# A decayed-attention and MXFP4 feed-forward layer: codes ahead of the next scales in each round, the first half's attention products between projection rounds, and a new order of the main list

## The chip, the cores and the metric

One core of a Trainium2 chip runs the whole layer in one launch. The metric is the time of one execution in microseconds (us) on the device. Its engines are named PE (TensorE), DVE (VectorE), ACT (ScalarE), POOL (GpSimd) and SP (SyncE, which only issues DMAs here). Each runs its own list of instructions in order, and they meet only at semaphores.

## What is computed

```python
# x: (2, 1024, 512).  xn = layernorm(x)
# attention: H = 16 heads of K = V = 32
q = xn @ Wq.T * K**-0.5;  k = xn @ Wk.T;  v = xn @ Wv.T;  g = log_sigmoid(xn @ Wg.T)
def step(S, (qt, kt, vt, gt)):               # along the 1024 positions
    S = S * exp(gt)[..., None] + kt[..., None] * vt[..., None, :]
    return S, einsum('bhk,bhkv->bhv', qt, S)
attn = layernorm(y, gamma, beta) @ Wo.T
# feed-forward: weights quantised to MXFP4 in blocks of 32 along the contraction
# (a power of two as scale, codes 0, .5, 1, 1.5, 2, 3, 4, 6 with a sign), F = 2048
ffn = gelu(xn @ dequant(up) + up_bias) @ dequant(down) + down_bias
out = x + attn + ffn
```

## The kernel before

The positions are cut into G = 4 groups g of 512 tokens (256 of each of the two sequences). The 512 features are DT = 4 blocks dt of 128, in two halves hf (dt 0 and 1, dt 2 and 3). After some 22 us of loading and the first layer norm there are two phases.

**The projection rounds (r = 0 to 15).** Round r projects group ORDER[r // 4] (2, 3, 0, 1) and block r % 4 onto m = 0 to 3 (gate, key, query, value), 12 matmuls of 512 columns for each m. ACT takes m = 0 to 2 out of PSUM (`projected`) and DVE takes m = 3 (`v_transposed`, line 643). PE may start m = 3 of round r + 1 only when DVE has taken m = 3 of round r out (line 901). Group 0, the first that the attention needs, is projected in rounds 8 to 11. Groups 1 to 3 are written to DRAM and come back later (`load_set`, 4 MB each). Beside this, one of 16 slices of the feed-forward weights is quantised in each round, in a chain over four engines: DVE finds the scales of slice i (lines 776 to 806), POOL multiplies (`scaled`, line 445), ACT takes the absolute value and the sign (lines 499 and 502), DVE makes the codes (lines 785 to 819), PE transposes them (`quantised_back`), ACT copies them out. `quantise(r + 1)` on DVE interleaves the scales of slice r + 1 with the codes of slice r. In rounds 1, 5 and 9 DVE also does the statistics and the normalising of the next group of x (lines 618 to 633), POOL then its low halves (line 434), and in the last round of a group PE transposes them (`halves_T`, line 892) after each m. For group 0, half 0, DVE does `decays` after round 12, `in_block` after round 13 and `rest_of_chain` after round 14.

**The main list (`MAIN`, made by `schedule`).** The large units are `up` (8 matmuls of 512 columns), `dn` (8) and `W` (output projection, 12): 144 of them, called ticks here and numbered from 0. Behind each large unit the list puts small parts of the attention, as many as a rate says: 2 for each tick up to the first layer norm (`LN`), 1.4 from there on. The small parts are 32 by 32 matmuls, in PARTS pieces for each (g, dt): `Ad` 2 (weights inside blocks of 8), `Al` 4 (levels 8 and 16), `U` 2 (states of the chunks) and `Y` 4 (outputs). Each part is 32 matmuls in the code and 64 matmul records with 64 weight loads in the trace, since the operands are float32. For each half DVE has a chain: `D` (decays, lines 669 to 673), `I` (`in_block`, lines 684 to 689, with two reciprocals), then `R` (levels, doublings, whole chunk, transposed keys), which release `Ad`, `Al` and `U`. `Ad` and `Al` results are merged into A by DVE (lines 728, 736, 740). `S` (`states`, lines 750 and 751) carries the states along the chunks, 16 instructions in a row, and releases `Y`. After all Y of a group come `yT` (transposes), `LN` on DVE, `lo` on POOL and `hT` (transposes) on PE, and then W.

Every small unit's result goes into one of two PSUM banks, gla0 and gla1, in turn: `turn` makes PE wait until the unit two places earlier in `BANK_TURN` has been taken out. The first two wait for the end of all projections, with `v_out` among them. All engines go through the same list, so the place of an item in it also sets the order of work on DVE, ACT and POOL. The main list's first items are up(0,0), then Ad of (0, 0).

## Time and profile before

| | us |
|---|---|
| median of three runs (lowest, highest) | 729.79 (724.34, 733.8) |
| the profiled execution | 731.82 |
| its span, first to last instruction | 730.0 |
| PE busy | 623.0 (85%) |
| DVE busy | 472.7 (65%) |
| ACT busy | 230.3 (32%) |
| POOL busy | 190.9 (26%) |
| mean granted TensorE clock | 0.96 |

A busy PE need not be a PE at its peak. In the views, "issue" is idle time for which no releaser is seen. A wait that sits on a separate instruction ahead of a small unit (`wait_apart`) is shown under that name too, so such a time has to be set against the other engines' rows. Times in a row are the start and then the duration, both us.

### The profile page before, as it was taken

Reading aid. Unit: us, or ns where it says so; the run is one execution under the profiler, and the core shown is the slowest. Engines: PE = TensorE matmul, PEld = TensorE weight load, DVE = VectorE, ACT = ScalarE, POOL = GpSimd, SP = SyncE. Lnnn points to the kernel's source line nnn. Section 1 sums busy time; section 2 is a strip of 40 time slices with the busy share of each in tenths; the row PEclk is TensorE's granted clock in tenths of the full one; section 3 lists DMA queues with packets and bytes.
Section 4 is the critical chain, followed back from the end, with each engine's and each line's share of the span. In section 5 each row is a group of like instructions: output and inputs, shape, how many; then the busy total and the mean of one; then the engine's idle time right before and its main releaser. Section 6 shows DMA issues by size and latency. Waiting matters only on the chain.

```text
span 730.0 us, 31355 instructions
## 1 busy us (share of the span) xinstructions
PE 623.0 (85%) x14667; PEld 344.2 (47%) x14728; DVE 472.7 (65%) x737; ACT 230.3 (32%) x320; POOL 190.9 (26%) x150
## 2 busy tenths in 40 slices
PE   0798999999994788878679999869899988999887
PEld 0344445444442454545345555535555544555443
DVE  5689889697995739573928929644955881822131
ACT  3636635446331132213122222321222323133241
POOL 1129242152111012112521122340122152111153
PEclk9999999999996789999989999979999998999999
DMA  9543634411314300000711000440100020100011
GB/s 275 180 170 116 226 149 174 145 58 59 144 58 168 124 4 5 4 4 23 266 64 63 4 4 4 183 167 21 45 4 5 3 62 2 62 4 5 4 44 72
DMA packets 33329, 57.95 MB, mean 79 GB/s; under 512 B 4784, under 2 KB 13104, under 8 KB 32176
## 3 DMA queue, kind: packets, MB, share of 16 engines
q1 hardware_dynamic: 29792, 55.65, 21.8%
q8 instruction: 115, 1.88, 1.0%
q10 hardware_dynamic: 3408, 0.31, 0.4%
q14 instruction: 14, 0.11, 0.1%
HBM read 37.07 MB, written 18.87 MB: 77 GB/s over the span
## 4 chain that ended last, share of the span: by engine, by line
PE 70%; DVE 13%; issue 11%; POOL 2%; ACT 2%; DMA 1%; DVEq 0%; SPq 0%; POOLq 0%
PE gla L959 18%; PE two L917 16%; PE acc L929 15%; PE gla L905 7%; PE acc L941 6%; PE two L905 4%; PE gla L892 2%; DVE nat L629 1%; DVE st L618 1%; POOL hid L445 1%; DVE qm L815 1%; PE gla L1011 1%; DVE qblk L776 1%; ACT X L490 1%; PE acc L892 1%
## 5 line engine op out<-in xcount | busy, mean ns | idle before, releaser
L473 POOL TENSOR_TENSOR hh<-hid,hh 128x512 f16<-128x512 f32 x64 | 77.4, 1209 | 362.0 <-ACT hh L584 362.0
L917 PE MATMUL two<-X,wup 128*128 128x512 f16 x512 | 128.8, 396 | 5.9 <-issue 5.9
L929 PE MATMUL acc<-wdn,hh 128*128 128x512 bf16 x451 | 113.9, 394 | 11.3 <-issue 11.0
L905 PE MATMUL two<-X,wT 128*128 128x512 f16 x384 | 87.6, 384 | 7.5 <-ACT X L490 4.7
L905 PE MATMUL gla<-X,wT 128*128 128x512 f16 x384 | 89.5, 384 | 3.6 <-ACT set L526 2.0
L584 ACT ACTIVATE hh<-hid 128x512 f16<-128x512 f32 x64 | 40.3, 630 | 163.9 <-PE acc L929 163.9
L577 ACT ACTIVATE hid<-two,bup 128x512 f32<-128x512 f32 x64 | 44.0, 688 | 148.1 <-PE two L917 148.1
L917 PEld LDWEIGHTS two<-X,wup 128*128 128x128 bf16 x512 | 46.8, 100 | 58.4 <-issue 13.1
L929 PEld LDWEIGHTS acc<-wdn,hh 128*128 128x128 f16 x512 | 46.7, 100 | 55.3 <-issue 10.0
L905 PEld LDWEIGHTS two<-X,wT 128*128 128x128 f16 x384 | 37.4, 99 | 53.6 <-ACT X L490 3.9
L959 PE MATMUL gla<-Q,K 32*32 32x16 f32 x4096 | 46.9, 181 | 15.7 <-issue 15.3
L445 POOL TENSOR_TENSOR hid<-ynT,qblk 128x1024 f32<-128x1024 f32 x16 | 31.8, 1990 | 106.2 <-DVE qblk L806 106.2
L905 PEld LDWEIGHTS gla<-X,wT 128*128 128x128 f16 x384 | 36.8, 99 | 47.4 <-issue 4.8
L959 PEld LDWEIGHTS gla<-Q,K 32*32 32x32 f32 x4096 | 41.0, 106 | 37.0 <-issue 36.7
L618 DVE BATCH_NORM_STATS2 st<-nat 128x6 f32<-128x512 f32 x32 | 21.4, 669 | 34.6 <-ACT nat L601 34.6
L434 POOL TENSOR_TENSOR hl<-nat,hl 128x512 f16<-128x512 f32 x28 | 41.5, 1503 | 8.7 <-DVE hl L633 8.7
L941 PE MATMUL acc<-woT,ynT 128*128 128x512 f16 x192 | 43.7, 380 | 0.0
L750 DVE TENSOR_TENSOR Stmp<-S,wT 128x128 f32<-128x128 f32 x32 | 10.2, 318 | 47.4 <-ACT S L589 46.4
L499 ACT ACTIVATE ynT<-hid 128x1024 bf16<-128x1024 bf16 x16 | 16.9, 1054 | 62.2 <-POOL hid L445 62.2
L736 DVE COPY_PREDICATED A<-msk,gla 128x256 f32<-128x256 uint8 x16 | 6.8, 425 | 44.0 <-PE gla L959 43.9
L815 DVE TENSOR_TENSOR qm<-qm,ynT 128x1024 bf16<-128x1024 bf16 x16 | 34.9, 2182 | 0.6
L959 PE MATMUL gla<-Qd,Kd 32*32 32x32 f32 x2048 | 24.5, 198 | 12.3 <-DVE hl L643 8.8
(129 smaller groups left out, 928.5 us busy)
## 6 DMA issues: line engine op xcount, KB each, us to landing
qkav_far<-set SPq DMA_DIRECT2D x8, 1024.0 KB, 5.0
wT<-qkav_far SPq DMA_DIRECT2D x8, 1024.0 KB, 10.9
nat<-in_L_attn_x_dram SPq DMA_DIRECT2D x8, 512.0 KB, 6.6
ynT<-in_L_ffn_up_kernel_dram SPq DMA_DIRECT2D x8, 512.0 KB, 3.6
ynT<-n_L_ffn_down_kernel_dram SPq DMA_DIRECT2D x8, 512.0 KB, 3.4
set<-qkav_far SPq DMA_DIRECT2D x4, 1024.0 KB, 9.9
nat<-in_L_attn_x_dram SPq DMA_DIRECT2D x16, 256.0 KB, 3.2
out_dram<-nat SPq DMA_DIRECT2D x16, 256.0 KB, 2.4
```

Of the source, the lines that this page charges most:

```text
L434: nc.gpsimd.tensor_tensor(hl[:, j, 1, :], nat[:, j, :], hl[:, j, 0, :], ALU.subtract).then_inc(ln_lo, 1)
L445: nc.gpsimd.tensor_tensor(qy.rearrange("p (n b) -> p n b", b=QB), qst.rearrange("p (n b) -> p n b", b=QB), qblk[:, 1, :].unsqueeze(2).to_b ...
L473: nc.gpsimd.tensor_tensor(hh[:, n % 2, 1, :], hid[:, n % 2, :], hh[:, n % 2, 0, :], ALU.subtract).then_inc(h_lo, 1)
L577: nc.scalar.activation(hid[:, n % 2, :], two[n % 2][:], ACT.Gelu_apprx_tanh, bias=bup[:, i:i + 1]).then_inc(h_f, 1)
L584: nc.scalar.activation(hh[:, n % 2, 0, :], hid[:, n % 2, :], ACT.Copy).then_inc(h_hi, 1)
L618: chain.mark(nc.vector.bn_stats(st[:, j, :], nat[:, j, :]))
L815: link(nc.vector.tensor_tensor(m, m, qsmall, ALU.add))
L905: last = nc.tensor.matmul(proj_bank[m][:], w[:, a, :], X[o % 2][:, b, t, :], start=(t == 0 and (a, b) == (0, 0)), stop=(t == DT - 1 and a ...
L917: last = nc.tensor.matmul(two[f % 2][:], wup[:, t, f * P:(f + 1) * P], X[g % 2][:, b, t, :], start=(t == 0 and b == 0), stop=(t == DT - 1 ...
L929: last = nc.tensor.matmul(acc[j][:], hh[:, f % 2, b, j * P:(j + 1) * P], wdn[:, f, :], start=(f == 0 and b == 0), stop=(f == FT - 1 and b ...
L941: nc.tensor.matmul(acc[j][:], ynT[:, a, t, j * P:(j + 1) * P], woT[:, b, t, :], start=False, stop=False)
L959: last = nc.tensor.matmul(dst[r], lhsT[r], rhs[r], start=start, stop=stop)
```

## The change

**Rounds.** On DVE `quantise(r + 1)` is split into `codes_of(r)` and, after it, `scales_of(r + 1)`. On ACT, `quantise(r)` now stands in round r, after `projected(r, 0)`; before it was `quantise(r + 1)`, after `projected(r, 1)`. On POOL `scaled(r + 1)` goes ahead of `scale_of`. The transposes of the next group's x start one place earlier (after m = 3 of the third round of a group) and so end after m = 2 of the fourth.

**Early products.** DVE does group 0, half 0 ahead of `v_transposed` of each round: `decays` in round 10, `in_block` in 11, the levels in 12, the rest of the chain and the two `Ad` merges in 13, the `Al` merges in 14, `decays` of half 1 in 15. PE does `Ad` of (0, 0) and (0, 1) in round 13, `Al` in 14 and `U` in 15, 16 parts in all, in the PSUM banks acc0 and acc2. The states of (0, half 0) follow round 15.

**Main list.** 176 parts in place of 192. The rate is 1.4 from the start. `R` is cut into `R1` (levels) and `R2` (the rest). In each group all Ad, Al and U of the second half now come before the first Y, both `S` are done by then, and the chain of the next group's half 0 (`D`, `I`, `R1`) is worked on ahead. `I` of a second half comes after both `Al` merges of the first. `LN` stands at tick 26 (27 before) for group 0 and 133 (132 before) for group 3, `hT` at 31 (32 before) and 137 and 138 (136 and 137 before).

```diff
-FIRST_RATE, RATE = 2, 1.4
+FIRST_RATE, RATE = 1.4, 1.4
...
-    queue = pieces("Ad", 0, 0)
-    for n, (g, hf) in enumerate(HALVES):
...
+    queue = [("I", 0, 1, 0), ("R1", 0, 1, 0), ("gap", 2, 0, 0)] + pieces("Y", 0, 0)
+    for g in range(G):
+        more = g + 1 < G
+        first = pieces("Ad", g, 1)
+        queue += first[:2] + [("R1", g, 1, 0)] + first[2:] + [("R2", g, 1, 0)] if g else first + [("R2", g, 1, 0)]
+        queue += [("S", g, 0, 0)] if g else []
+        queue += [("D", g + 1, 0, 0)] if more else []
+        queue += pieces("Al", g, 1)
+        queue += [("I", g + 1, 0, 0)] if more and g else []
+        queue += pieces("U", g, 1) + [("S", g, 1, 0)]
+        queue += [("I", g + 1, 0, 0)] if more and not g else []
+        queue += [("R1", g + 1, 0, 0)] if more else []
+        queue += pieces("Y", g, 0) if g else [("gap", STATES_GAP, 0, 0)]
+        queue += pieces("Y", g, 1)
+        queue += [("carry", g, 0, 0), ("carry", g, 1, 0)] if more else []
+        queue += [("yT", g, j, 0) for j in range(NT)] + [("LN", g, 0, 0)]
+        if more:
+            queue += pieces("Ad", g + 1, 0) + [("R2", g + 1, 0, 0), ("D", g + 1, 1, 0)]
+            queue += pieces("Al", g + 1, 0) + [("I", g + 1, 1, 0)]
+            queue += pieces("U", g + 1, 0)
...
+EARLY = [(kind, 0, dt) for kind in ("Ad", "Al", "U") for dt in range(2)]
...
+            if (kind, g, i) in EARLY:
+                return acc[2 * i]
... ACT, in round r
                 projected(r, 0)
-                projected(r, 1)
...
-                quantise(r + 1)
+                if r:
+                    quantise(r)
...
+                projected(r, 1)
                 projected(r, 2)
... DVE, in round r
+                codes_of(r)
+                scales_of(r + 1)
                 if r % DT == 1 and r // DT + 1 < G:
...
-                quantise(r + 1)
+                if r == 10:
+                    decays(0, 0)
+                if r == 11:
+                    in_block(0, 0)
+                if r == 12:
+                    levels_of_chain(0, 0)
+                if r == 13:
+                    rest_of_chain(0, 0)
+                    for t in range(2):
+                        weights_out_in_block(0, t)
+                if r == 14:
+                    for t in range(2):
+                        weights_out_levels(0, t)
+                if r == 15:
+                    decays(0, 1)
                 v_transposed(r)
+                if r == 15:
+                    states(0, 0)
... PE, after m of round r
+                    j = (dt - 2) * 4 + m - 3
+                    if o + 1 < G and 0 <= j < NT:
...
+                        halves_T(o + 1, j, x_bank[j % 2])
+                    if r == 13 and m < 2:
+                        for part in range(PARTS["Ad"]):
+                            weights_in_block(0, m, part)
+                    if r == 14 and m >= 2:
+                        for part in range(PARTS["Al"]):
+                            weights_levels(0, m - 2, part)
+                    if r == 15 and m >= 2:
+                        for part in range(PARTS["U"]):
+                            chunk_states(0, m - 2, part)
```

## Rows read from the trace of the kernel before

**Rows 1.** The page, granted clock in tenths, 40 slices of 18.25 us.
```profile
PEclk9999999999996789999989999979999998999999
```

**Rows 2.** Timeline of PE in the rounds; idle before and releaser in brackets.
```profile
58.61 1.97 PE L905 MATMUL gla<-X,wT 128*128 128x512 f16 x5 [1.97 <-ACT set L526]
...
79.79 5.35 PE L905 MATMUL two<-X,wT 128*128 128x512 f16 x24 [1.12 <-ACT X L490]
...
183.68 5.34 PE L905 MATMUL two<-X,wT 128*128 128x512 f16 x24
...
194.49 5.34 PE L905 MATMUL two<-X,wT 128*128 128x512 f16 x24
...
212.15 3.19 PE L905 MATMUL gla<-X,wT 128*128 128x512 f16 x14 [1.51 <-ACT nat L526]
```

**Rows 3.** Timeline of PE, the first small unit of the main list.
```profile
228.05 1.93 PE L959 MATMUL gla<-Qd,Kd 32*32 32x32 f32 x128 [8.83 <-DVE hl L643]
```

**Rows 4.** Windows: stretch, its us, PE, PEld, DVE, ACT, POOL busy, clock, DMA share, GB/s.
```profile
217.34:341.61 124.27, 94.36 (x3562) 56.42 (x3574) 76.35 (x113) 26.96 (x42) 17.20 (x14) 0.90 0.13 46
278.53:316.88 38.35, 31.55 (x1356) 19.62 (x1361) 26.06 (x37) 8.98 (x14) 6.22 (x5) 1.00 0.02 5
394.74:459.12 64.38, 60.25 (x2150) 35.23 (x2161) 48.43 (x67) 17.61 (x28) 13.37 (x11) 1.00 0.03 10
508.06:579.45 71.39, 65.58 (x2357) 38.42 (x2368) 52.75 (x73) 18.93 (x30) 14.89 (x12) 1.00 0.06 19
```

**Rows 5.** The chain that ended last, in order of time, main list.
```profile
229.99 3.36 PE two L917 x8
...
363.96 5.57 issue
...
403.10 1.83 PE two L917 x8
```

**Rows 6.** Timeline of DVE, rounds 9 and 12 to 15.
```profile
137.99 0.65 DVE L618 BATCH_NORM_STATS2 st<-nat 128x6 f32<-128x512 f32 x1
...
146.16 1.21 DVE L776 TENSOR_REDUCE qblk<-ynT 128x32 f32<-128x1024 f32 x1
...
184.52 0.65 DVE L669 TENSOR_SCALAR set<-set 128x1024 f32<-128x1024 f32 x1
...
188.33 1.22 DVE L776 TENSOR_REDUCE qblk<-ynT 128x32 f32<-128x1024 f32 x1
...
191.22 2.28 DVE L815 TENSOR_TENSOR qm<-qm,ynT 128x1024 bf16<-128x1024 bf16 x1
...
196.04 3.31 DVE L684 RECIPROCAL Qd<-suf 128x512 f32<-128x512 f32 x1
...
204.96 1.21 DVE L776 TENSOR_REDUCE qblk<-ynT 128x32 f32<-128x1024 f32 x1
...
212.66 0.65 DVE L656 TENSOR_TENSOR suf<-suf,set 128x512 f32<-128x512 f32 x1
...
222.94 0.38 DVE L785 TENSOR_SCALAR qm<-ynT 128x1024 bf16<-128x1024 bf16 x1
...
224.50 0.69 DVE L815 TENSOR_TENSOR qm<-qm,ynT 128x1024 bf16<-128x1024 bf16 x1
...
227.09 0.71 DVE L643 STREAM_TRANSPOSE hl<-gla 128x512 f32<-128x512 f32 x1
```

**Rows 7.** Timelines of POOL and of ACT, round 13.
```profile
190.96 2.00 POOL L445 TENSOR_TENSOR hid<-ynT,qblk 128x1024 f32<-128x1024 f32 x1 [13.68 <-DVE qblk L806]
...
192.99 1.06 ACT L499 ACTIVATE ynT<-hid 128x1024 bf16<-128x1024 bf16 x1 [3.33 <-POOL hid L445]
```

**Rows 8.** The chain that ended last between 471 and 484 us.
```profile
475.80 4.06 issue
```

**Rows 9.** Timeline of DVE around the first hT.
```profile
354.38 3.35 DVE L684 RECIPROCAL Qd<-suf 128x512 f32<-128x512 f32 x1
...
368.47 0.42 DVE L736 COPY_PREDICATED A<-msk,gla 128x256 f32<-128x256 uint8 x1
```

More of the change, by code:

```diff
@@ L60 @@
 PARTS = {"Ad": 2, "Al": 4, "U": 2, "Y": 4}
-HALVES = [(g, hf) for g in range(G) for hf in range(2)]
-FIRST_RATE, RATE = 2, 1.4
+FIRST_RATE, RATE = 1.4, 1.4
 STATES_GAP, NORM_GAP = 3, 4
@@ L526, in projected, with states_out @@
                 nc.scalar.activation(target(o, dt)[:, m, :], proj_bank[m][:], func, scale=scale).then_inc(proj_out, 1)
+            def states_out(g, i):
+                act.wait_ge(u_mm, 4 * g + i + 1)
+                if g and i % 2 == 0:
+                    act.wait_ge(carry, 2 * (g - 1) + i // 2 + 1)
+                nc.scalar.activation(S[:, i, :, 1:, :], bank_of("U", g, i)[:].rearrange("p (b c v) -> p b c v", b=B, c=CB),
+                                     ACT.Copy).then_inc(u_out, 1)
             act.dma_start(Q8[:, 0, 0:64], masks).then_inc(c_in, 16)
@@ L547, in _ @@
                 o, dt = r // DT, r % DT
+                n = o + 1
                 projected(r, 0)
-                projected(r, 1)
-                if o + 1 < G and dt == 3:
-                    n = o + 1
+                if n < G and dt == 3:
                     if n >= 2:
                         act.wait_ge(X_far[n % 2], 16)
-                    for j in range(NT):
-                        transposed(n, X[n % 2], j, x_bank[j % 2])
-                quantise(r + 1)
+                    transposed(n, X[n % 2], 0, x_bank[0])
+                if r:
+                    quantise(r)
+                if n < G and dt == 3:
+                    transposed(n, X[n % 2], 1, x_bank[1])
+                projected(r, 1)
+                if n < G and dt == 3:
+                    transposed(n, X[n % 2], 2, x_bank[0])
                 projected(r, 2)
+                if n < G and dt == 3:
+                    transposed(n, X[n % 2], 3, x_bank[1])
                 if r < LATE:
@@ new lines, in codes_of @@
+            def codes_of(n):
+                m = qm[:, n % 2, :]
+                bits = m.bitcast(U16)
+                dve.wait_ge(q_abs, n + 1)
+                if n >= 2:
+                    dve.wait_ge(q_TT, n - 1)
+                clamped = chain.mark(nc.vector.tensor_scalar(m, qabs, 2.0, 12.0, ALU.max, ALU.min))
+                nc.vector.tensor_scalar(qsmall, qabs, 2.0, SMALL_TO_INTEGER, ALU.min, ALU.add).then_inc(q_m, 1)
+                dve.wait_ge(dve_step, clamped)
+                link(nc.vector.tensor_scalar(bits, bits, 32.0, None, ALU.add))
+                link(nc.vector.tensor_scalar(bits, bits, 0xFFC0, None, ALU.bitwise_and))
+                scl = qblk[:, 2 + n % 2, :].bitcast(BF16).rearrange("p (n two) -> p n two", two=2)[:, :, 1:2]
+                dve.wait_ge(q_m, n + 1)
+                link(nc.vector.tensor_tensor(m, m, qsmall, ALU.add))
+                link(nc.vector.scalar_tensor_tensor(blk(m), blk(m), -130.0, scl.to_broadcast([P, QW // QB, QB]),
+                                                    ALU.add, ALU.mult))
+                dve.wait_ge(q_sign, n + 1)
+                nc.vector.tensor_tensor(m, m, qsign[:, n % 2, :], ALU.mult).then_inc(q_code, 1)
@@ L841, in _ @@
                 low_halves(m, 1)
-            quantise(0)
+            scales_of(0)
             for r in range(ROUNDS):
+                codes_of(r)
+                scales_of(r + 1)
                 if r % DT == 1 and r // DT + 1 < G:
@@ L847, in _ @@
                     normalise(n)
-                quantise(r + 1)
-                v_transposed(r)
-                if r == 12:
-                    decays(0, 0)
-                if r == 13:
-                    in_block(0, 0)
-                if r == 14:
-                    rest_of_chain(0, 0)
+                if r == 10:
[9 more added lines that the diff above has]
+                if r == 14:
+                    for t in range(2):
+                        weights_out_levels(0, t)
+                if r == 15:
+                    decays(0, 1)
+                v_transposed(r)
+                if r == 15:
+                    states(0, 0)
                 if r == 1:
@@ L927, in down @@
                         pe.wait_ge(comb, 4 * (g - 1) + j + 1)
+                    if f == 0 and g == 0 and j in (0, 2):
+                        pe.wait_ge(u_out, j // 2 + 1)
                     for b in range(2):
```

112 lines of the change are left out of this document (30 added, 82 removed).

## The prediction

> **What bounds the kernel now.** I read the granted clock first [rows 1]: full nearly everywhere, but lower in slices 13 to 15 (slice 13 begins at 219 us), 21 and 27. Something starves PE just after the projection rounds. The chain that ended last lies on PE for most of its length, so PE's own list has to be laid out in time.
>
> In the rounds PE is close to full: from one round to the next it takes 10.81 us where nothing waits [rows 2]. Four kinds of idle time stand out: 1.97 us in round 2, 1.12 us after the last transposes of a group (three times, one row shown) and 1.51 us in round 15 [rows 2]. The rounds end at about 217.3 us. After one `up`, PE stands for 8.83 us, until DVE has done its last `v_transposed`, which is queued behind the whole chain of group 0, half 0 [rows 3, 6]. Then the clock is down, and an `up` takes 3.36 us in place of 1.83 [rows 5].
>
> Ticks 0 to 26 take 124.3 us [rows 4]. A large unit costs 1.83 us (an `up`; a `dn` costs the same with its short wait) [rows 5]. In two stretches at rate 1.4, 22 ticks with 31 parts and 24 ticks with 34 parts, the small parts therefore cost (64.4 - 40.3) / 31 = 0.78 and (71.4 - 43.9) / 34 = 0.81 us each; I take 0.79. At rate 2, 10 ticks with 20 parts give (38.35 - 18.3) / 20 = 1.00 [rows 4]. So in ticks 0 to 26 the work at the price of the sparse stretches is 27 x 1.83 + 52 x 0.79 + 3.0 (four yT, two transposed slices) = 93.5 us. The other 31 us are the 8.8 of standing, 6 for the slow clock (two `up` and two `dn` at about 1.5 more each), and some 16 for the dense list and for waits on DVE, whose reciprocals (3.3 us each) stand ahead of its short merges. The same happens at the first `hT`: PE stands 5.57 us while DVE does `I` from 354.38 on and merges `Al` only at 368.47 [rows 5, 9].
>
> **Rounds, taken away.** `quantise` on ACT no longer holds up the copies of m = 1 and 2, and the last transpose has an m of work behind it: 1.97 + 3 x 1.12 + 1.51 = 6.8 us go.
>
> **Rounds, DVE.** Codes start when ACT has the absolute value, which follows `projected(r, 0)`: 2.6 (a quarter of a round) + 0.7 + 1.06 [rows 7], so 4.5 us into a round. Codes take 4.2 us clean (222.94 to 227.09) [rows 6]. In round 13 one of them took 2.28 in place of 0.69 while POOL ran for 2.00 [rows 6, 7]. Ahead of the scales, codes run before POOL is released. I count 1.6 us of such slowing for other work that lies behind the scales, and 6.0 for codes under the low halves in round 10. Scales alone: 1.2 + three small ones = 1.8. `v_transposed` 0.7. A plain round needs 4.5 + 4.2 + 1.8 + 0.7 = 11.2 us, and PE needs the result only when it comes to m = 3 of the next round, three m of 2.6 and a transposed slice of 0.4 later, 10.8 + 8.2 = 19.0 us after the round's start: no wait. In rounds 10 and 11 each transpose of x adds 0.45.
>
> With t = 0 at the start of round 9: statistics add 8.2 (137.99 to 146.16), so DVE ends round 9 at 19.4 and PE waits 0.4; round 5 likewise. Round 10: 19.4 + 6.0 + 1.8 + 3.8 (`decays`, 184.52 to 188.33) + 1.6 + 0.7 = 33.3. PE wants it at 32.0 and waits 1.3. Round 11: + 4.2 + 1.8 + 8.9 (`in_block`, 196.04 to 204.96) + 0.7 = 48.9. PE wants it at 44.1 and waits 4.8. Round 12: levels are about half of the 10.3 from 212.66 to 222.94, so + 4.2 + 1.8 + 5.3 + 1.6 + 0.7 = 62.5, wanted at 62.3. Round 13: the rest 5.1 and the first `Ad` merge end at 75.9, and `Al` on PE wants it at 73.3: 2.6 [rows 6]. Together 0.8 + 1.3 + 4.8 + 0.2 + 2.6 = 9.7 us of new waits. The slow clock behind the longest of them I put at 1.5, one unit as in [rows 5].
>
> **Rounds, PE.** 16 parts move in. Bounds 0.79 (sparse) and 1.00 (dense) [rows 4]: 12.6 to 16.0. Al comes in bursts, Ad and U between full groups of 12 matmuls, so I take 13.2. Rounds: -6.8 + 9.7 + 1.5 + 13.2 = **+17.6**; they end at 234.9.
>
> **Main list, ticks 0 to 26.** 33 parts are left: 49.4 + 33 x 0.79 = 26.1, + 3.0, so 78.5. The first Y waits for the states, 16 x 0.33 us after the end of `U`, against three `up`: 0.3. The 4 MB load starts at the end of the rounds; in a later one PE stood 4.06 us in the middle of a unit [rows 8]. Bounds 0 and 4.1, I take 2.0, as few parts stand here. 80.8 against 124.3: **-43.5**. DVE has about 53 us of work in these 81, and each chain is done one or more ticks before PE asks for it; the last, `S` of half 1, comes about with its Y at tick 20.
>
> **The rest.** Three parts more than before lie behind tick 27: +2.4. At the first `hT` the `Al` merge stands behind `R2` and `D` (9 us) and no longer behind `D` and `I`: 5.57 becomes 2.0, and the slow clock (1.5) goes. Groups 1 and 2 gain 1.0 and 0.7. `I` of a second half starts later, after the `Al` merge: 10 us are left until its Ad is asked for, and it takes 9 to 11 with the merge: +2 over groups 1 and 2. Sum: **-2.4**. The tail is the same chain one tick later and one tick shorter: 0.
>
> 730.0 + 17.6 - 43.5 - 2.4 = 701.7, so **702**. The span (730.0) and the median (729.79) agree, so the number stands for the median too.
>
> **Two rules weighed.** The 4.06 us in [rows 8] lie between two matmuls of one `up`, where the code has no wait, so I read them and part of the 1.00 as instructions that came late. The Trainium skill (Runtime: NRT & Kernel Launch, Instruction fetch mechanics) says that instructions come in blocks of 16 KiB and that the cost of crossing into the next is mostly hidden. By it the 2.0 would be nil and the early parts 12.6, and the time 699. The row speaks against it. For codes under POOL, the Trainium skill (SBUF — State Buffer, SBUF: two separate sides) says that DVE and GpSimd share a port pair as an exclusive lock, so that one waits for the whole of the other. By it each overlap costs 2.0 in place of 1.6, over two places (rounds 10 and 12) about 0.6 more. The row lies a little below.
>
> **Rivals.**
> *The list is no better than its density.* If PE still waits for DVE in the main list as now, only the 8.8 and the slow clock go, and of the 16 us of dense list and waits all but the 2.3 I still charge come back: 702 + 13.6 = 716. For it: DVE's work is not smaller. Against: DVE is busy 76.35 of 124.27 us there, and reciprocals no longer precede merges.
> *DVE holds the rounds longer.* Codes in rounds 11 to 14 at 6.0 in place of 4.2 and each chain step slowed: some 10 us more before PE, 712. For it: these rounds have no slack on DVE. Against: POOL is idle when codes start.
> *The change does not move the end of the standing* (slower). PE works strictly in order, so an early product that waits holds every projection behind it. If each of the six insertions exposes as much as the longest such wait in the main list, 5.57 us [rows 5], that is 33 us in place of the 2.6 counted: 702 + 31 = 733, slower than before. It decides from 5.1 us each (28 / 6 + 0.4). Against: I find only one of the six waiting.
> *More than expected.* If the waits in rounds 10 to 13 are hidden (DVE's work 10 us less late) and nothing is lost under the load, 702 - 12 = 690.
>
> **Chances and range.** Forecast, 692 to 711: 0.60. More: 0.10. DVE holds the rounds (711 to 715): 0.10. List no better (715 to 722): 0.14. Slower side, around 733: 0.06. With 688 to 720 less than 2 in 10 is left out. A measurement of this kernel tells about 2% from no change, that is below 715.2 or above 744.4: faster 0.80, same 0.17, slower 0.03.
>
> **What would show it.** Rounds end at 235, not 217. PE's wait for `v_transposed` in round 12 is 3 to 7 us, and one of 2 to 3 us ahead of `Al` in round 14. No 8.83 us after the first `up`, and no slow clock there. Tick 27 begins at 316 (341.6 before). L815 falls from 2.28 us to near 0.7, as codes come before POOL. A gap of about 2 us stays at the first `hT`. I am wrong if ticks 0 to 26 take over 95 us, or if the rounds end after 245.

## The result, and the profile after

The changed kernel takes 723.18 us (median of 20 runs, 718.67 to 729.87), the kernel before on the same chip 729.57 (20 runs, 723.29 to 735.53): a ratio of 0.9918, interval [0.9895, 0.9941]. The profiled execution has a span of 722.4 us against 730.0. So it is a little faster, by about 0.8%, where 702 was forecast. The measured time lies above the whole range of 688 to 720.

The page after, its line for PE and the granted clock in tenths:

```profile
PE 635.0 (88%) x14728; PEld 346.4 (48%) x14728; DVE 461.5 (64%) x736; ACT 230.9 (32%) x320; POOL 189.4 (26%) x150
...
PEclk9999998999998879989999999999999989999999
```

The stretch of low clock of [rows 1] is still there, in slices 13 to 15 of 18.06 us, around the rounds' end and the first `Y`; slice 7 (from 108 us) and slice 18 (from 307 us) are new, and each begins at a wait shown below. Three windows cut the span as the prediction did: rounds, ticks 0 to 26, rest (columns as in [rows 4]):

```profile
22.00:239.81 217.81, 202.22 (x2009) 100.63 (x2009) 175.28 (x286) 91.43 (x117) 59.95 (x37) 0.95 0.34 118
239.81:334.44 94.63, 80.61 (x2367) 45.88 (x2361) 57.46 (x86) 28.55 (x43) 16.27 (x14) 0.89 0.17 59
334.44:722.40 387.96, 348.55 (x10334) 196.59 (x10328) 215.31 (x340) 101.57 (x152) 110.46 (x90) 0.97 0.15 52
```

The rounds of the kernel before, by the same view:

```profile
22.00:217.34 195.34, 185.56 (x985) 88.57 (x986) 167.66 (x261) 91.82 (x117) 62.47 (x37) 0.98 0.37 131
```

The sum of the prediction, term by term, against these cuts:

| | before | predicted | after | off by |
|---|---|---|---|---|
| rounds end | 217.3 | 234.9 (+17.6) | 239.8 (+22.5) | +4.9 |
| ticks 0 to 26 | 124.3 | 80.8 (-43.5) | 94.6 (-29.7) | +13.8 |
| rest | 388.4 | 386.0 (-2.4) | 388.0 (-0.4) | +2.0 |
| span | 730.0 | 701.7 | 722.4 | +20.7 |

Timeline of PE after, from the rounds into the main list (idle time before, and its releaser, in brackets):

```profile
108.63 3.59 PE L914 MATMUL gla<-X,wT 128*128 128x512 f16 x8 [4.69 <-DVE set L655]
...
171.04 0.62 PE L901 MATMUL acc<-idh,hl 128*128 128x128 f16 x8 [2.05 <-ACT X L491]
171.50 4.44 PE L914 MATMUL gla<-X,wT 128*128 128x512 f16 x12
...
186.81 2.76 PE L914 MATMUL gla<-X,wT 128*128 128x512 f16 x12 [2.65 <-DVE set L655]
...
213.41 2.18 PE L972 MATMUL acc<-Q,K 32*32 32x16 f32 x146 [2.17 <-issue]
216.84 1.69 PE L972 MATMUL acc<-Q,K 32*32 32x16 f32 x110 [1.25 <-issue]
218.46 5.23 PE L914 MATMUL gla<-X,wT 128*128 128x512 f16 x12
...
247.65 0.33 PE L972 MATMUL gla<-A,set 32*32 32x32 f32 x8 [2.49 <-DVE S L765]
...
254.94 0.32 PE L972 MATMUL gla<-set,S 32*32 32x32 f32 x5 [4.55 <-issue]
255.19 3.59 PE L940 MATMUL acc<-wdn,hh 128*128 128x512 bf16 x8
```

Three things are to be seen. The 8.83 us of [rows 3] are gone. In the rounds the longest wait lies in round 6 (at 108.63), where no early product is near. And just behind the rounds PE stands twice for the first `Y`: 2.49 us for the states, and then 4.55 us five matmul records before the end of the third part, where the code has no wait; the `dn` behind it costs 3.59 in place of 1.83. The chain that ended last shows the same stop, and its twin in the second burst of `Y`, some 60 us on (a burst: several small parts in a row with no large unit between them):

```profile
247.65 2.73 PE gla L972 x143
250.38 4.55 issue
...
255.26 3.53 PE acc L940 x8
...
309.88 1.57 PE gla L972 x98
311.45 2.45 issue
...
314.76 3.53 PE acc L940 x8
```

**Where round 6's wait comes from.** Timelines of DVE, then of POOL, then of ACT, rounds 3 to 5 of the changed kernel:

```profile
69.02 6.67 DVE L803 TENSOR_SCALAR qm<-ynT 128x1024 bf16<-128x1024 bf16 x1 [2.56 <-ACT ynT L500]
...
84.48 0.43 DVE L803 TENSOR_SCALAR qm<-ynT 128x1024 bf16<-128x1024 bf16 x1 [2.56 <-ACT ynT L500]
```

```profile
67.86 4.07 POOL L461 TENSOR_TENSOR woT<-K,woT 128x2048 f16<-128x2048 f32 x1
71.87 1.80 POOL L464 MEMSET A<- 128x2048 f32 x1
73.61 1.80 POOL L466 MEMSET K<- 128x2048 f32 x1
81.45 1.91 POOL L447 TENSOR_TENSOR hid<-ynT,qblk 128x1024 f32<-128x1024 f32 x1 [6.04 <-DVE qblk L793]
90.67 1.91 POOL L447 TENSOR_TENSOR hid<-ynT,qblk 128x1024 f32<-128x1024 f32 x1 [7.31 <-DVE qblk L793]
```

```profile
83.39 1.06 ACT L500 ACTIVATE ynT<-hid 128x1024 bf16<-128x1024 bf16 x1 [6.06 <-POOL hid L447]
```

The first instruction of the codes takes 6.67 us, where it takes 0.43 beside an idle POOL; it starts while POOL works off a block of three instructions that prepare W and clear A and K (lines 461 to 466), and it ends at 75.7, just behind them (75.4). Then DVE is late and can't catch up, because the four engines now hand the slices on in a ring: POOL starts at 81.45, ACT at 83.39, the codes at 84.48, then codes 4.2 and scales 1.8, and POOL again at 90.67. That is 9.22 us for one slice, against a round of 10.8: only 1.6 us of the delay are made good in each round, while DVE itself stands for 2.56 us in each. The statistics of round 5 come on top, and PE waits 4.69 us.

The block as such is not new. In the kernel before it stood on the codes too, at another of their instructions:

```profile
66.47 4.99 DVE L816 SCALAR_TENSOR_TENSOR qm<-qm,qblk 128x1024 bf16<-128x1024 bf16 x1
71.49 0.69 DVE L819 TENSOR_TENSOR qm<-qm,qsign 128x1024 bf16<-128x1024 bf16 x1
```

L816 takes 1.23 elsewhere, so the block cost 3.8 us there and costs 6.2 now. L819 ran beside the first of the two clears (70.31 to 72.11) at its usual 0.69, so the clears did not hold every DVE instruction. And PE had no wait in round 6. New are the instruction that is caught and the ring that keeps the delay.

### The profile page after: what moved, and what is told of

It is laid out like the page before. It is cut to its first block, busy times and chain, and to the rows that moved or that the text cites. A ratio compares the mean times of both kernels' runs of the same rounds, so it can differ in the third digit from the quotient of the medians.

```text
span 722.4 us, 31412 instructions
## 1 busy us (share of the span) xinstructions
PE 635.0 (88%) x14728; PEld 346.4 (48%) x14728; DVE 461.5 (64%) x736; ACT 230.9 (32%) x320; POOL 189.4 (26%) x150
## 4 chain that ended last, share of the span: by engine, by line
PE 63%; DVE 23%; issue 8%; POOL 3%; ACT 2%; DMA 1%; DVEq 0%; SPq 0%; POOLq 0%; ACTq 0%
PE gla L972 16%; PE acc L940 15%; PE two L926 14%; PE gla L914 5%; PE acc L952 4%; PE two L914 4%; DVE qblk L788 2%; DVE qm L811 2%; DVE qm L803 2%; PE acc L972 2%; DVE st L630 1%; DVE Qd L696 1%; DVE Kd L697 1%; POOL hid L447 1%; PE gla L901 1%
## 5 line engine op out<-in xcount | busy, mean ns | idle before, releaser
L940 PE MATMUL acc<-wdn,hh 128*128 128x512 bf16 x512 | 130.2, 399 | 0.5 <-issue 0.4
L926 PE MATMUL two<-X,wup 128*128 128x512 f16 x512 | 123.2, 385 | 1.1 <-issue 1.1
L914 PE MATMUL gla<-X,wT 128*128 128x512 f16 x384 | 94.7, 400 | 7.4 <-DVE set L655 7.3
L972 PE MATMUL gla<-Q,K 32*32 32x16 f32 x3584 | 41.2, 181 | 16.8 <-issue 10.4
L972 PEld LDWEIGHTS gla<-Q,K 32*32 32x32 f32 x3584 | 35.9, 106 | 35.6 <-issue 35.3
L436 POOL TENSOR_TENSOR hl<-nat,hl 128x512 f16<-128x512 f32 x28 | 43.1, 1557 | 16.7 <-DVE hl L645 16.7
L803 DVE TENSOR_SCALAR qm<-ynT 128x1024 bf16<-128x1024 bf16 x16 | 14.4, 901 | 26.3 <-ACT ynT L500 26.3
L972 PE MATMUL gla<-A,set 32*32 32x32 f32 x1024 | 23.2, 203 | 6.5 <-DVE S L765 4.0
L878 DVE COPY S<-S 128x128 f32<-128x128 f32 x6 | 1.9, 318 | 41.9 <-PE gla L972 41.9
L972 PEld LDWEIGHTS gla<-A,set 32*32 32x32 f32 x1024 | 20.2, 112 | 16.6 <-issue 16.4
```

The source lines that it names most:

```text
L436: nc.gpsimd.tensor_tensor(hl[:, j, 1, :], nat[:, j, :], hl[:, j, 0, :], ALU.subtract).then_inc(ln_lo, 1)
L803: clamped = chain.mark(nc.vector.tensor_scalar(m, qabs, 2.0, 12.0, ALU.max, ALU.min))
L914: last = nc.tensor.matmul(proj_bank[m][:], w[:, a, :], X[o % 2][:, b, t, :], start=(t == 0 and (a, b) == (0, 0)), stop=(t == DT - 1 and a ...
L926: last = nc.tensor.matmul(two[f % 2][:], wup[:, t, f * P:(f + 1) * P], X[g % 2][:, b, t, :], start=(t == 0 and b == 0), stop=(t == DT - 1 ...
L940: last = nc.tensor.matmul(acc[j][:], hh[:, f % 2, b, j * P:(j + 1) * P], wdn[:, f, :], start=(f == 0 and b == 0), stop=(f == FT - 1 and b ...
L972: last = nc.tensor.matmul(dst[r], lhsT[r], rhs[r], start=start, stop=stop)
```

## The experiments

All ratios are to the kernel before on the same chip. "First `up`" is the time at which the rounds are over (217.3 before, 239.8 in the changed kernel).

**The rounds alone.** The reordered rounds are kept; the old list and the old chain of group 0 come back, with no early products.

```diff
-FIRST_RATE, RATE = 1.4, 1.4
+FIRST_RATE, RATE = 2, 1.4
-    queue = [("I", 0, 1, 0), ("R1", 0, 1, 0), ("gap", 2, 0, 0)] + pieces("Y", 0, 0)
+    queue = pieces("Ad", 0, 0)
...
-EARLY = [(kind, 0, dt) for kind in ("Ad", "Al", "U") for dt in range(2)]
+EARLY = []
```

> The changed order inside the rounds alone (codes ahead of the next scales, the ACT and POOL orders and the earlier transposes of x), with no early products, group 0's chain behind v_transposed as in the kernel before, and the old main list. My theory now: each round's quantising is a closed loop of DVE scales, POOL, ACT, DVE codes of 9.2 us, so a delay on DVE is worked off by only 1.6 us a round, and the delay that POOL's 7.7 us block causes in round 3 still stands when the statistics of round 5 come. So the 6.8 us taken away are given back by waits of 0.9, 4.7 and 2.0 us in rounds 3, 6 and 11: rounds end at 217 to 220 us, the 8.8 us of standing stay, and the time is 728 to 733. The prediction's account (DVE free at the start of each plain round) expects rounds that end at 211 and a time of 722 to 725.

737.34 us, ratio 1.0051 [1.0009, 1.0092], span 735.0; the first `up` at 215.9. The timeline of its PE:

```profile
108.73 3.53 PE L902 MATMUL gla<-X,wT 128*128 128x512 f16 x8 [4.70 <-DVE set L654]
...
229.03 1.93 PE L958 MATMUL gla<-Qd,Kd 32*32 32x32 f32 x128 [11.21 <-DVE hl L654]
```

The three waits that the expectation names are there (0.88, 4.70 and 1.73 us), the rounds' end and the time lie outside what it gives (217 to 220 and 728 to 733). The wait of round 6 is here too, so it belongs to the new order of the rounds and not to the early products. The rounds give 1.4 us of earlier end in place of the 6.8 that were taken away in the prediction, and PE stands 11.21 us in place of 8.83 before the first small unit, which starts 1 us later than before: alone, this part gives nothing.

**The list without early products.** The new list, with the 16 parts at its head and at rate 2.

```diff
-FIRST_RATE, RATE = 1.4, 1.4
+FIRST_RATE, RATE = 2, 1.4
-    queue = [("I", 0, 1, 0), ("R1", 0, 1, 0), ("gap", 2, 0, 0)] + pieces("Y", 0, 0)
+    queue = pieces("Ad", 0, 0) + [("D", 0, 1, 0)] + pieces("Al", 0, 0) + pieces("U", 0, 0)
+    queue += [("S", 0, 0, 0), ("I", 0, 1, 0), ("R1", 0, 1, 0), ("gap", 2, 0, 0)] + pieces("Y", 0, 0)
```

> The changed rounds and the new order of the list, but the 16 parts of group 0, half 0 are not made between projection rounds: they open the main list, at rate 2 until the first layer norm, with the chain for them behind v_transposed as in the kernel before. It is to be read against rounds_only, which has the same rounds and the old list (735.0 span, ratio 1.005). If the early products carry the gain, this stays within 4 us of rounds_only: 8.8 to 11 us of standing after the first up, a span of 731 to 737. If the order of the list carries it, the span is 718 to 725 and the ratio 0.99 or less.

737.59 us, ratio 1.0067 [1.0024, 1.011], span 737.7; PE stands 11.21 us before the first small unit, as in rounds_only. The new order of the list gives nothing by itself. Rate 2 belongs to this kernel: at 1.4 the list with the 16 parts doesn't close, the last `yT` and the last `LN` are left over behind the 144 large units. All the gain lies in the early products together with the sparser list that they allow: 722.4 against 737.7 us of span. The next run shows that the early products alone don't carry it.

**The early products with the old rate.** The changed kernel with its first stretch at rate 2, so that the same small parts stand closer together.

```diff
-FIRST_RATE, RATE = 1.4, 1.4
+FIRST_RATE, RATE = 2, 1.4
```

> The changed kernel with rate 2 up to the first layer norm, as the list before had, in place of 1.4. The same parts stand denser: the first layer norm comes at tick 19 and not 26, the last at 126. Theory (the sparse first part is a gain of its own, since at 2 parts a tick instructions arrive at 3.5 us per 256 and DVE's chains come late): the stretch up to the first layer norm costs 10 us or more above the price of its units, and the whole is 3 to 8 us slower than the changed kernel, 725 to 731. Rival (density does not matter, only the early products do): 720 to 724.

746.52 us, ratio 1.0206 [1.0161, 1.0251]: slower than the kernel before. Everything behind the rounds, as a window:

```profile
240.11:748.00 507.89, 427.93 (x12637) 245.92 (x12688) 283.19 (x426) 129.91 (x194) 132.14 (x104) 0.94 0.15 51
```

507.9 us against 482.6 (94.63 + 387.96) at 1.4; the granted clock is 0.94. The expectation of 3 to 8 us was far too low. With the early products but at rate 2 the kernel is also slower than list_no_early_b, which has neither (1.0206 and 1.0067): the gain needs both.

Density itself has only the smaller part of the 25 us. The list is denser up to tick 19 and then again at 1.4. ACT takes the `up` of tick 56 out at these times, first in the changed kernel and then in this one:

```profile
437.21 0.69 ACT L594 ACTIVATE hid<-two,bup 128x512 f32<-128x512 f32 x1 [2.36 <-PE two L926]
```

```profile
451.61 0.69 ACT L594 ACTIVATE hid<-two,bup 128x512 f32<-128x512 f32 x1 [2.48 <-PE two L926]
```

That is 14.4 us later, with some 10 parts more done, which are 8 us at 0.79: by tick 56 the dense head has cost about 6 us, by one profile of each kernel. The other 19 or so are lost behind it, where both lists have the rate 1.4 but `LN`, `W` and DVE's chains stand at other places. The longest waits there are 3.90 us at 455.71, inside a small part, 4.38 at 510.53, for DVE's `R1`, and 4.30 at 600.68, ahead of an `hT`.

**POOL's block in pieces.** The three instructions that stood in round 2's place are spread over rounds 6, 7, 8 and 10, each behind the codes of its round.

```diff
-                if r == 2:
+                if r in (6, 7):
                     pool.wait_ge(wo_hi, 1)
+                    pool.wait_ge(q_code, r + 2)
+                    ts = slice(2 * (r - 6), 2 * (r - 6) + 2)
...
+                if r == 8:
                     pool.wait_ge(row_mm, 1)
+                    pool.wait_ge(q_code, r + 2)
                     nc.gpsimd.memset(A[:], 0.0).then_inc(zeros, 1)
+                if r == 10:
+                    pool.wait_ge(wo_lo, 2)
+                    pool.wait_ge(q_code, r + 2)
                     nc.gpsimd.memset(K8_16[:], 0.0).then_inc(zeros, 1)
```

> The changed kernel, with POOL's 7.7 us block of round 2 (low half of the output weights, two clears) cut into four pieces in rounds 6, 7, 8 and 10, each behind the codes of its round. Theory: the 6.7 us codes instruction of round 3 goes back to 0.4, the 4.7 us wait of PE in round 6 and the 0.9 us in round 3 go, rounds end 4 to 6 us earlier (234 to 236), and the time is 717 to 719. Rival: the loop has no slack for the pieces either, so the wait moves to round 10 or 11 and the time stays within 2 us of 723.

721.31 us, ratio 0.9841 [0.9784, 0.9897], span 718.3; first `up` at 236.5. Its DVE, the same instruction as at 69.02 above, and its PE:

```profile
69.10 0.43 DVE L809 TENSOR_SCALAR qm<-ynT 128x1024 bf16<-128x1024 bf16 x1 [2.56 <-ACT ynT L506]
```

```profile
118.18 0.62 PE L907 MATMUL acc<-idh,hl 128*128 128x128 f16 x8 [1.74 <-ACT X L497]
...
152.22 2.76 PE L920 MATMUL gla<-X,wT 128*128 128x512 f16 x12 [1.00 <-DVE set L661]
...
182.96 4.06 PE L920 MATMUL gla<-X,wT 128*128 128x512 f16 x12 [4.96 <-DVE set L661]
```

6.67 became 0.43 and the wait of round 6 is gone. This shows the block as the cause of both, in the new order of the rounds. But the rounds gain only 3.3 us, since waits of 1.74 and 1.00 appear and the one of round 12 grows from 2.65 to 4.96: PE, no longer held in round 6, reaches `in_block`'s round sooner.

**That, and one of ACT's copies of x ahead of quantise.**

```diff
                     transposed(n, X[n % 2], 0, x_bank[0])
+                    transposed(n, X[n % 2], 1, x_bank[1])
                 if r:
                     quantise(r)
-                if n < G and dt == 3:
-                    transposed(n, X[n % 2], 1, x_bank[1])
```

> after_pool_pieces (718.3 span) and, on ACT, the copy of the second transposed tile of x ahead of the quantiser's in the last round of a group. Theory: PE's waits of 0.85, 1.74 and 2.04 us ahead of the last transposes of x are ACT standing at the quantiser's copy, which waits for POOL, with the copy of x behind it. They go, but in round 12 DVE is late anyway, so only two of the three are gained: rounds end 2 to 3 us earlier, at about 234, span 715.5 to 717. Rival: DVE sets the rounds' end, and nothing is gained: 718.

719.96 us, ratio 0.9802 [0.9765, 0.984], span 717.9. Of the waits behind ACT one of 0.59 is left, and three behind DVE have come or grown in their place (2.16 at 151.17, 1.87 at 165.80, and 5.12 at 181.90). The rounds end at 235.8, 0.7 earlier.

**The quantiser's old order.** The changed kernel, but DVE interleaves scales and codes again, with ACT (second part of the diff) and POOL as before.

```diff
-                codes_of(r)
-                scales_of(r + 1)
...
                     normalise(n)
+                quantise(r + 1)
...
-                if r:
-                    quantise(r)
                 projected(r, 1)
+                quantise(r + 1)
```

> The changed kernel with the quantiser's old order only: on DVE scales of slice r + 1 interleaved with codes of slice r, on ACT the absolute values one round ahead, on POOL scale_of first. Early products, transposes and main list as changed. Theory: POOL and ACT then have a whole round for a slice, the loop is open, and the 4.7 us wait in round 6 goes, while codes take some 3 us more a round under POOL, which the plain rounds hide: rounds end at 234 to 238 and the time is 717 to 722. The prediction's account, in which codes ahead of scales are what makes room for the early chain: rounds end at 243 or later, and the time is 726 or more.

720.97 us, ratio 0.9834 [0.9756, 0.9912], span 717.8; first `up` at 238.6. POOL's block stands where it stood, and yet PE has no wait in round 6: it takes the block and the ring together. The old order has waits of its own, behind ACT:

```profile
81.02 7.04 PE L932 MATMUL two<-X,wT 128*128 128x512 f16 x24 [3.33 <-ACT X L492]
...
177.55 7.04 PE L932 MATMUL two<-X,wT 128*128 128x512 f16 x24 [3.42 <-ACT X L492]
```

To compare the two orders on one chip, the changed kernel ran once more beside this one:

> The changed kernel itself, on the same chip as the two that follow, since the earlier variants were timed on other chips than it. Expected 722 to 724 us, ratio to the kernel before near 0.991.

> The changed kernel with the quantiser's old interleaved order, beside the changed kernel on one chip. Theory (the codes ahead of the scales are not needed, and cost as much as they give): 2 to 4 us less than the changed kernel, as the profiled spans had it (717.8 against 722.4). Rival (the difference in ratio came from the chip): within 1 us of it.

724.9 us, ratio 0.9883 [0.9835, 0.9932], against 721.05 us, ratio 0.985 [0.9812, 0.9887]. The intervals overlap, so the cost of the swap isn't proved; but codes ahead of the scales give nothing here that the early products need.

**The chain of group 0 behind `v_transposed`.** DVE takes m = 3 out first and only then does `decays`, `in_block` and so on.

```diff
+                v_transposed(r)
                 if r == 10:
                     decays(0, 0)
...
-                v_transposed(r)
```

> The changed kernel, with group 0's early chain on DVE in rounds 10 to 15 put behind v_transposed of the same round and no longer ahead of it. Theory: DVE stands for ACT for 2.6 to 3.5 us after v_transposed in plain rounds, and the chain fits there. The 2.65 us wait of PE in round 12 goes, the 2.17 us wait for the Ad merge ahead of Al in round 14 goes or shrinks, and the 4.7 us wait in round 6 stays: main list starts at 235 to 237 (239.8), span 718 to 720. Rival (the chain's length sets the end of the rounds wherever it stands): main list at 239 to 240, span 722.

730.1 us, ratio 0.9974 [0.9943, 1.0006], span 725.8, where 718 to 720 was expected. The 2.65 us of round 12 go as intended, but PE then stands for the chain itself:

```profile
213.54 2.17 PE L972 MATMUL acc<-Q,K 32*32 32x16 f32 x146 [7.54 <-issue]
...
250.29 0.33 PE L972 MATMUL gla<-A,set 32*32 32x32 f32 x8 [5.09 <-DVE S L765]
```

7.54 before `Al` in place of 2.17, and 5.09 before `Y` in place of 2.49. The order in the change is the better one: in rounds 10 to 14 PE waits for whatever DVE is given last. With pieces, T1 and a thinner head of the list it stays so, with the new quantiser and with the old:

> Codes ahead of scales as changed, with POOL's block in pieces, the second x copy ahead of the quantiser's, the chain behind v_transposed, and at most 2 parts a tick up to tick 26. Theory: the single effects add: rounds end at 231 to 234, one of the two instruction waits in ticks 2 to 22 goes: span 712 to 716, ratio to the kernel before 0.972 to 0.980. Rival: the effects overlap, since DVE's order serves one backlog only: 716 to 718.

> As new_order_all, but the quantiser in its old interleaved order on DVE, ACT and POOL. If codes ahead of scales are worth something once the other waits are gone, this is slower than new_order_all by 2 us or more (715 to 720). If an open chain is what counts, it is equal or up to 4 us faster (709 to 715).

726.53 us, ratio 0.9909 [0.9878, 0.994], and 723.72 us, ratio 0.9887 [0.985, 0.9924], with 7.65 and 5.10 us at the same two places in the first. Both missed what was expected of them (712 to 716, and 709 to 720), and neither reaches pieces_and_T1 (0.9802). The profiled execution of the first was also its fastest (719.96; the others 723 to 728), so its profile doesn't tell what its median lost.

**The stop inside the first Y.** Three runs ask what it is. First, half of the 4 MB load is held back until after the sixth `dn`:

```diff
-            load_set(1)
+            load_set(1, (0, 1))
+            sp.wait_ge(set_in[1], 32)
+            sp.wait_ge(dn_mm, 6)
+            load_set(1, (2, 3))
```

> The changed kernel, with the 4 MB load of group 1 at the end of the rounds cut in two: features 0 and 1 at once, features 2 and 3 only after dn(0, 5). Theory: the 4.56 us in the middle of the first Y part are instructions that arrive late behind that load, and the slow clock after it follows from them. With the load over by 247, they shrink to about 1 us: 5 us less in ticks 0 to 7, 1 to 2 of them given back near tick 13, span 717 to 719. Rival: the burst of three Y parts after a wait alone uses up the instructions at hand, whatever DMA does: the wait stays at 3 us or more and the span at 720 to 723.

726.16 us, ratio 0.9881 [0.9846, 0.9916]. The stop is 3.33 us here (chain, first line below) and 4.55 in the changed kernel. But in after_again, the changed kernel run once more, it is 3.77 (second line), and in five other runs with the same burst it is 3.86 to 5.00. So this run doesn't show what the load has of it. A stop of 2.24 us appears at 293.45, and the time as a whole is no better.

```profile
249.84 3.33 issue
```

```profile
252.09 3.77 issue
```

Second, no tick up to 26 may have more than two parts (the first rate is 1.5, so that `LN` stays at its tick):

```diff
-FIRST_RATE, RATE = 1.4, 1.4
+FIRST_RATE, RATE = 1.5, 1.4
...
-        todo = min(todo, 2) + rate
+        todo = min(todo, 0.9 if tick < 27 else 2) + rate
```

> The changed kernel, with at most 2 parts behind one tick up to tick 26 (the remainder is capped at 0.9 in place of 2) and a first rate of 1.5 in place of 1.4, so that the layer norms stand at the same ticks 26 and 133. Bursts of three Y parts (384 instructions with their weight loads) after a wait at ticks 2 and 20 are gone. Theory: the wait of 2.46 us inside the Y of tick 20 goes (the 1.55 for the states stays), the one inside tick 2 stays in part, since the load is still there: span 719 to 721. Rival: they are waits on another engine, and stay with their lengths: 722 to 724.

723.2 us, ratio 0.984 [0.9801, 0.988], span 721.7. The chain of this kernel:

```profile
247.40 1.28 PE gla L972 x80
...
248.84 1.67 PE acc L940 x7
250.51 0.57 PE gla L972 x43
251.08 3.20 issue
```

The stop has moved one tick on and is 3.20 us; the one at 311.45 is gone. Third, the first four Y parts, those of block 0, are left with one of their two products, 32 matmul records each in place of 64:

```diff
-                    tiles(dst, sets[g % 2][:, 3, dt, r], A[:, dt, c, :], True, False)
+                    if g or dt:
+                        tiles(dst, sets[g % 2][:, 3, dt, r], A[:, dt, c, :], True, False)
...
```

> The first four Y parts, those of (0, 0), are left with one of their two products: 32 matmul records each in place of 64 (that output is then wrong). Theory (in the middle of the third part PE has run out of instructions; it stood for 4.55 us after 199 matmuls of the burst): the burst is now 96 matmuls, the stop within it is gone or shows behind it in the dn or the parts after, and together the waits after the first Y are under 4.55 by 1 us or more. Rival (something in the third part itself makes PE wait, whatever the number of instructions ahead of it): a wait of 4 to 5 us stays within these parts.

716.29 us in a single run, span 714.5. (In the changed kernel the trace has 187 matmul records of the burst ahead of the stop, not 199.) Its PE and its chain:

```profile
249.43 1.50 PE L972 MATMUL gla<-set,S 32*32 32x32 f32 x96 [2.49 <-DVE S L765]
```

```profile
250.93 0.33 issue
251.26 2.26 PE acc L940 x7
253.52 0.38 PE gla L972 x32
```

The wait for the states is the same 2.49, but the stop is gone, and what is left in that place is 0.33. The `dn` behind takes 2.26 for seven of its matmuls, against 3.53 for eight. From the wait's end to the end of this `dn` it is 4.1 us, and 11.1 in the changed kernel (247.65 to 258.79), for only 96 matmul records less, some 1.4 us. The second burst, which this run leaves whole, keeps its stop (2.18 us at 307.90). So the first stop hangs on how many instructions the burst has; it is no wait in the code.

What ends it can be read from the transfers of instructions. PE's come in the packets of the queue q8: 115 packets of 16 KB for its 29456 matmul and load records, 256 each. Here are 12 us of the changed kernel around the second stop (306 to 318), and then the time from 252.4 to 252.6, within the first stop:

```profile
DMA  0000000000000000020000000000002000000000
...
q8 instruction: 2, 0.03, 1.4%
```

```profile
q8 instruction: 1, 0.02, 34.8%
```

In a dense stretch of the kernel before (280 to 300 us) five packets stand 3.7 us apart, but that shows no limit of the supply: PE works off 2717 records in 38.35 us there [rows 4], so it needs a packet every 3.6 us. The first view has one at 311.3 and the next at 315.0. The stop (311.45 to 313.91) ends before the second, but 2.6 us after the first. The same distance comes back at stop after stop:

| run | stop begins | packet | stop ends | from packet to end |
|---|---|---|---|---|
| after, first Y | 250.38 | 252.5 | 254.94 | 2.4 |
| after_again, first Y | 252.09 | 253.4 | 255.86 | 2.5 |
| after_split_load, first Y | 249.84 | 250.6 | 253.17 | 2.5 |
| after_no_burst, first Y | 251.08 | 251.8 | 254.28 | 2.5 |
| after, second Y | 311.45 | 311.3 | 313.91 | 2.6 |
| before, within an `up` [rows 8] | 475.80 | 477.2 | 479.86 | 2.7 |

In 29 stops of 1.1 us and more, read in twelve runs in the middle of a unit, the packet comes 2.4 to 2.9 us ahead of the end (to 0.1 us). In the waits for a semaphore looked at, at 247.65, 309.88 and 592.99 in the changed kernel and at 510.53 and 600.68 in after_rate2, no packet stands at that distance. So these stops end with the delivery of instructions, though no row names a packet as the releaser. The first burst's packets come 0.7 to 2.1 us after the stop begins in the four rows above, with the 4 MB load still running or just over; the second burst's comes before it. That speaks for a share of the load, but its size scatters by 0.8 between the first two rows, which are the same kernel.

The Trainium skill (Runtime: NRT & Kernel Launch, Instruction fetch mechanics) has the blocks of 16 KiB, and with them the rows agree; that crossing into the next is mostly hidden, the rows contradict by 2.45 and 4.55 us.

**The best of it together.** Pieces, ACT's copy first, and no burst at the head of the list.

> POOL's block in pieces, ACT's second copy of x ahead of quantise, and at most two parts behind each of the first ticks, together. If the gains add: the first two gave 4.5 us of span and the last 0.7, so 717 us of span and a median 5 to 6 us under that of the changed kernel. If the slow clock behind the first wait of Y swallows the last: no better than the first two, 718.

718.42 us, ratio 0.981 [0.977, 0.9849], span 716.5; the changed kernel on the same chip had 724.9 and 0.9883. The rounds' gain is there, the list's is small: a stop of 1.31 us at 249.60 in place of 4.55, but 2.15 us for the states at the second `Y`. By the ratio it is level with pieces_and_T1. Both are faster than the kernel before, and their medians are 3 to 6 us below those of the changed kernel; the interval of this one still touches that of the changed kernel on the same chip ([0.9835, 0.9932]).

## Why the prediction was wrong

The main mechanism was right: the 8.83 us and what follows them went, and the gain came where it was placed. Its size was wrong, -29.7 for the 43.5 forecast, and with +4.9 in the rounds and +2.0 in the rest little is left of it.

**"Ticks 0 to 26 ... 80.8 against 124.3" is the step that failed most (13.8 of the 20.7 us).** The work of 78.5 was priced well. What was added to it was not: "The first Y waits for the states ... 0.3" and "Bounds 0 and 4.1, I take 2.0" for the load. The 2.0 were too little and the 0.3 too. Measured were 2.49 and 1.55 for the states of both halves, 4.55 and 2.45 of stops inside the bursts that follow these waits, five waits of 0.4 to 0.9 that sum to 2.7, and 3.5 for two `dn` at the lower clock (3.59 and 3.59 in place of 1.83): 17.3 in all, and the parts themselves came out about 1 us under their price. The wait for the states was mis-sized because `S` was counted from the end of `U` at 0.33 a step, 16 steps, 5.3 us, against 5.5 of `up`. But the copy of U's result and the start took 0.7 us, and two steps took 1.15 and 1.21 in place of 0.29 while POOL worked.

The stops were priced as a nuisance of the load, by one row [rows 8]. Half of the load held back changed the stop by no more than two profiles of one kernel differ; half of the burst's products away removed all of it. The term that was missing is this: after a wait PE finds several parts due at once, runs through them at 0.65 to 0.9 us each with no large unit between, and outruns its instructions. I had a number in [rows 4] (1.00 at rate 2 against 0.79) and used it as a price of dense lists, but not for a burst in a sparse one. The rule of the Trainium skill that I weighed against the row (Runtime: NRT & Kernel Launch, Instruction fetch mechanics) was rightly put behind the row: the 4.06 us end 2.7 us after an instruction packet, like the other stops.

**"Together 0.8 + 1.3 + 4.8 + 0.2 + 2.6 = 9.7 us of new waits"** gave about the right sum for rounds 10 to 13 by the wrong parts, and missed the largest wait.
- Round 6: 0.4 predicted, 4.69 measured. The step "codes start 4.5 us into a round ... no wait" assumed that each round starts clean. POOL's block in round 3 held the codes for 6.67 us, and the ring of 9.22 us keeps the delay alive. Taking the block apart removed it.
- "`quantise` on ACT no longer holds up the copies": in the last rounds of two groups it does, 0.86 at 70.90 and 2.05 at 171.04, since `quantise` waits for POOL and the copy of x stands behind it. Moved ahead of it, both are gone, and DVE takes most of it back.
- Round 12: 4.8 predicted, 2.65 measured. It comes to 4.96 and 5.12 as soon as the other delays are taken away. So the working for DVE there was right, but for a PE that hadn't been held before.
- `Al` in round 14: 2.6 predicted, 2.17 measured. The rest of the 14.4 us of waits is 1.25 and 0.77 of stops inside and behind `Al`'s burst.
- "The slow clock behind the longest of them I put at 1.5": this term was far too small. PE's busy time in the rounds rose by 16.7 us (185.56 to 202.22). The 16 parts have 10.9 of that, from start to start in the timeline (0.68 each, where 13.2 was priced), so some 5.8 are left for units at the lower clock, more than there were before: groups of 12 matmuls take 5.30 at 108.63, 4.44 at 171.50 and 5.23 at 218.46, in place of 2.75. That parts and clock together come near 13.2 + 1.5 is luck.
- PE's idle time in the rounds rose by 5.8 us (195.34 - 185.56 = 9.8, and 217.81 - 202.22 = 15.6), where 9.7 - 6.8 = 2.9 was forecast. In this is a fall of 1.7 that was in no sum: a wait near the start of the rounds is 1.01 in this profile, and 2.71 before and 2.70 in rounds_only.

**"The rest: -2.4"** was -0.4. The `Al` merge behind `R2` and `D` does hold PE, not at the first `hT`, where no wait over 1 us is left, but at group 2's (4.51 us at 592.99, with a slow `dn` of 3.16 behind it). And `Al` now waits three times for `R1`, 2.19 us at 389.19, 2.34 at 509.26 and 1.61 at 629.47, which wasn't in the sum.

**The rivals.** "The list is no better than its density" (716) came nearest in its number. But its mechanism, that PE still waits for DVE as before, is not what the trace has: waits for DVE are 4.0 us in ticks 0 to 26, and stops for instructions and the lower clock are the most of the rest. "DVE holds the rounds longer" (712) was half right: the rounds end 4.9 us late, by the delay of round 3 and the lower clock, and not by rounds 11 to 14. The slower rival needed 5.1 us at each of six insertions; PE waits 2.17 at one of them. The hidden-waits case (690) has nothing for it.

Of the marks set: no 8.83, `Al`'s 2 to 3 us and L810's 0.69 (L815 before) held; tick 27 at 334.4 for 316 and round 12's 2.65 for 3 to 7 didn't. The slow clock behind the first `up` went, but came back behind the waits of `Y` (0.89 in ticks 0 to 26, 0.90 before). The limit of 95 us for ticks 0 to 26 was just kept (94.6), too wide a limit to be of use against a forecast of 81.

## What to carry to other kernels

Price a stretch by what happens right after each wait in it, not by its mean rate, and give each wait the lower clock that follows it: an engine that is released with several small units due works them off in a burst, may outrun its instructions, and then pays for the stop and for the clock behind it (3.59 us for a `dn` in place of 1.83). When an engine stands where the code has no wait, look how long before the end an instruction packet came. When a chain that runs over several engines is reordered, work out the time of its ring (here 9.22 us against a round of 10.8) and look for every long instruction of the neighbour that a link of it can now start under, over all rounds and not only near the edit. And try the parts of a compound change alone and in pairs: here the new rounds and the new list gave nothing, and the early products gave something only with the sparser list.

## What the runs showed of the hardware that was not expected

- A single DVE instruction, bf16 to bf16 with one input, was stretched from 0.43 to 6.67 us by a run of three POOL instructions of 4.07, 1.80 and 1.80 us. It wasn't let in between them, and ended 0.3 us behind the last. In the kernel before, a DVE instruction of 0.69 us with two inputs ran at full speed beside a clear of the same kind. Under POOL's low halves the one-input instructions take up to 1.38 in place of 0.42 (57.01 to 60.93 in the changed kernel).
- PE stands 1.1 to 5.5 us within runs of 32 by 32 float32 matmuls with no semaphore in them, and twice in the middle of an `up`. In 29 such stops a 16 KB packet of instructions comes 2.4 to 2.9 us ahead of the end; in five waits for a semaphore none comes at that distance. With half of the burst's products left out (96 matmul records before the `dn` in place of 192), the first stop is gone.
- The length of the same stop in the same kernel differs from one profile to the next: 4.55 and 3.77 us.
- Early products with rate 2 at the head of the list cost 25 us more over the main list than with 1.4, some 3% of the kernel; about 6 of them lie up to tick 56, the rest where both lists have the same rate.
